# Message multiplication of a graph network kernel in two parts, with two semaphores

### What does this kernel compute?

```python
xl = (x @ W).reshape(N, H, C)
a_src = jnp.sum(xl * att_src[None], axis=-1)
a_dst = jnp.sum(xl * att_dst[None], axis=-1)
e = jax.nn.leaky_relu(a_src[src] + a_dst[dst], NEG_SLOPE)
m = jax.ops.segment_max(e, dst, num_segments=N)
m = jnp.where(jnp.isfinite(m), m, 0.0)
ex = jnp.exp(e - m[dst])
denom = jax.ops.segment_sum(ex, dst, num_segments=N)
alpha = ex / (denom[dst] + 1e-16)
out = jax.ops.segment_sum(alpha[:, :, None] * xl[src], dst, num_segments=N)
```

### What does the change do?

In layers 1 to 3 the multiplication of a chunk is done by two instructions, on tiles 0 to 5 and on tiles 6 to 12. The first increments a new semaphore, `first_messages`, the second the old one, `messages`. GpSimd's gathers wait for the first before tile 0 and for the second before tile 6 (in all layers), and so do the sums of layers 1 to 3 on TensorE. In layer 0 both semaphores are incremented together.

```diff
+    FIRST = 6
...
+        first_messages = chunk_sem("messages_of_first_tiles_ready")
...
             def edges(l, c, b, h, early=False):
                 pool.wait_ge(idx_loaded[b], 16 * (PAIRS * l + h + 1))
                 if not early:
-                    pool.wait_ge(messages, past(l, c - 2))
+                    pool.wait_ge(first_messages, past(l, c - 2))
                 pool.sem_inc(gather_paced, 1)
                 for t in range(K):
+                    if t == FIRST and not early:
+                        pool.wait_ge(messages, past(l, c - 2))
+                        pool.sem_inc(gather_paced, 1)
                     nc.gpsimd.indirect_dma_start(
...
                     if l == 0 and k in (0, 4, 8, 12):
                         pe.wait_ge(hidden[k // 4], past(0, c))
+                    if l and k == FIRST:
+                        pe.wait_ge(messages, past(l, c))
...
-                pe.wait_ge(messages, past(l, c))
+                pe.wait_ge(first_messages, past(l, c))
                 if l == 1:
                     pe.wait_ge(maxf_kept, gpast(l, c))
                 sums(l, c, b, SW if l == 1 else MW, None)
...
                 dve.wait_ge(pre_added[3], past(0, c))
+                dve.sem_inc(first_messages, 1)
                 dve.sem_inc(messages, 1)
...
                 dve.wait_ge(wgt_turned, gpast(l, c))
-                tt(msg[:, b, :, 0:MW].rearrange("p k (h f) -> p k h f", h=H),
-                   G[:, b, :, 0:MW].rearrange("p k (h f) -> p k h f", h=H),
-                   ps_wgt.rearrange("p (h k) -> p k h", h=H).unsqueeze(3).to_broadcast([P, K, H, FW]),
-                   ALU.mult).then_inc(messages, 1)
+                for k0, k1, done_with in ((0, FIRST, first_messages), (FIRST, K, messages)):
+                    tt(msg[:, b, k0:k1, 0:MW].rearrange("p k (h f) -> p k h f", h=H),
+                       G[:, b, k0:k1, 0:MW].rearrange("p k (h f) -> p k h f", h=H),
+                       ps_wgt.rearrange("p (h k) -> p k h", h=H)[:, k0:k1, :].unsqueeze(3)
+                       .to_broadcast([P, k1 - k0, H, FW]), ALU.mult).then_inc(done_with, 1)
```

### Where does the old version spend its time?

One profiled execution on the slowest core, in us unless ns is written; L12 is line 12 of the kernel. 1 busy time (PEld: TensorE's weight loads), 2 busy tenths in 40 slices (PEclk: granted clock), 3 DMA queues, 4 the chain that ended last, 5 costly groups with the idle time before them and its releaser, 6 DMA issues.

```text
span 8718.0 us, 141280 instructions
## 1 busy us (share of the span) xinstructions
PE 6423.1 (74%) x41611; PEld 5772.8 (66%) x41612; DVE 5149.0 (59%) x13620; ACT 2061.7 (24%) x7255; POOL 6270.1 (72%) x6594
## 2 busy tenths in 40 slices
PE   6777777777677777777677777777766777777775
PEld 6777777775566666666566666666655666666664
DVE  4333333345666666666676666666666666666666
ACT  2222222223322222222132222222222222222222
POOL 5777777775677777777557777777756777777774
PEclk8888888888888888888768888888877888888886
DMA  4222232232222222222232222222222222222221
GB/s 118 78 78 80 78 80 78 78 80 71 72 66 68 67 69 68 68 67 69 58 85 69 69 69 69 70 69 69 70 64 72 69 70 69 69 70 69 70 69 50
DMA packets 425593, 625.68 MB, mean 72 GB/s; under 512 B 189754, under 2 KB 305737, under 8 KB 425285
## 3 DMA queue, kind: packets, MB, share of 16 engines
q0 software_dynamic: 206336, 462.61, 19.8%
q1 hardware_dynamic: 218910, 160.84, 6.9%
q10 hardware_dynamic: 296, 1.65, 0.1%
HBM read 598.03 MB, written 26.58 MB: 72 GB/s over the span
## 4 chain that ended last, share of the span: by engine, by line
POOL 40%; issue 22%; PE 18%; DVE 12%; DMA 4%; DVEq 3%; ACT 1%; SPq 0%; POOLq 0%; ACTq 0%
POOL G L568 39%; PE ps L760 8%; PE ps L713 5%; DMA G<-rows,idx 3%; DVE msg L1356 2%; DVE acc L1263 2%; DVEq L1237 2%; DVE memb L1183 1%; PE ps L781 1%; DVE acc L1253 1%; DVE shared L1310 1%; DVE shared L1318 1%; PE ps L732 1%; PE ps L735 1%; DVE shared L1311 1%
## 5 line engine op out<-in xcount | busy, mean ns | idle before, releaser
L568 POOL DMA_INDIRECT G<-rows,idx x6448 | 6128.7, 950 | 2075.6 <-issue 1920.0
L760 PE MATMUL ps<-membT,shared 128*104 128x128 f32 x9672 | 1872.4, 371 | 2.2 <-ACT membT L925 2.2
L713 PE MATMUL ps<-msg,memb 128*128 128x136 f32 (+2 forms) x12896 | 1702.2, 291 | 98.9 <-DVE msg L1356 95.8
L760 PEld LDWEIGHTS ps<-membT,shared 128*104 128x104 f32 x9672 | 1710.3, 249 | 20.1 <-issue 3.0
L713 PEld LDWEIGHTS ps<-msg,memb 128*128 128x128 f32 x12896 | 1619.4, 199 | 125.3 <-issue 65.8
L1183 DVE TENSOR_TENSOR memb<-rel,ps 128x768 f32<-128x768 f32 x1488 | 1044.2, 730 | 1091.0 <-PE ps L713 1084.3
L1263 DVE TENSOR_TENSOR acc<-acc,ps 128x136 f32 (+2 forms) x3472 | 1024.1, 295 | 563.8 <-DVE acc L1263 361.3
L732 PE MATMUL ps<-shared,membT 128*128 x3224 | 742.8, 317 | 496.7 <-DVE msg L1276 449.5
L703 PE MATMUL ps<-ident,memb 128*128 128x128 f32 x6448 | 991.7, 292 | 131.4 <-DVE memb L1183 103.6
L925 ACT ACTIVATE membT<-ps 128x512 f32<-128x512 f32 x1984 | 948.0, 505 | 43.9 <-PE ps L703 39.7
L703 PEld LDWEIGHTS ps<-ident,memb 128*128 128x128 f32 x6448 | 769.6, 149 | 263.4 <-issue 157.5
(11 more groups left out here) (182 smaller groups left out, 4552.0 us busy)
## 6 DMA issues: line engine op xcount, KB each, us to landing
G<-rows,idx POOLq DMA_INDIRECT x6448
shared<-marks_all SPq DMA_DIRECT2D x372, 156.0 KB
shared<-in_edge_attr SPq DMA_DIRECT2D x124, 256.0 KB
shared<-in_edge_attr SPq DMA_DIRECT2D x124, 160.0 KB
rows<-msg SPq DMA_DIRECT2D x36, 288.0 KB, 2.7
idx<-in_src SPq DMA_DIRECT2D x496, 6.5 KB
xrows<-msg SPq DMA_DIRECT2D x24, 256.0 KB, 2.2
memb<-xrows SPq DMA_DIRECT2D x24, 256.0 KB, 3.1
```

What stands on the lines that cost most here:

```text
L568: nc.gpsimd.indirect_dma_start(G[:, b, t, 0:rows[l].shape[1]], None, rows[l], bass.IndirectOffsetOnAxis(idx[:, b, t:t + 1], 0)).then_inc(g ...
L713: last = mm(ps_sum[k // 2][:, 0:width], memb[:, b, k * P:(k + 1) * P], msg[:, b, k, 0:width], start=k % 2 == 0, stop=k % 2 == 1 or k == K - 1)
L760: last = mm(ps_sc[b][0:JH, :], adz[:, k // 2, K - 1 - k:K - 1 - k + JH], membT[:, k, :], start=k == 0, stop=False)
```

### How long did it take before?

| | |
|---|---|
| time, median of three | 8715.66 us |
| the profiled execution, its time / its span | 8719.76 us / 8718.0 us |
| TensorE matmuls busy | 6423.1 us (74%) |
| VectorE busy | 5149.0 us (59%) |
| ScalarE busy | 2061.7 us (24%) |
| GpSimd busy | 6270.1 us (72%) |
| the gathers (L568) on GpSimd, 6448 of them | 6128.7 us, 950 ns each |
| idle on GpSimd before them, all / of it issue | 2075.6 us / 1920.0 us |
| the message multiplication (L1356), 372 of them | 742.7 us, 1997 ns each |

### What did the forecast say?

GpSimd's gathers were taken as the floor, reached in layers 2 and 3, with layer 1 50 us above it in a loop through TensorE and VectorE. Gain 30 us less 5 us: 8716 - 25 = 8691 us, between 8668 and 8717.

### What happened to the run time?

The edit saved 0.5% of the run time.

The kernel after takes 8675.96 us, the median of eight runs (8671.33 to 8679.78), against 8715.39 us of the kernel before, measured beside it: a ratio of 0.995 with a 95% interval of 0.994 to 0.9961, so 39.4 us less. The profiled execution after has a span of 8667.9 us, 50.1 us under the one of before; it took 8669.7 us, a little less than each of the eight, so the 39.4 us of the medians are the difference to explain.

The account below looks back on a forecast made before the run.

Parts of the forecast that it names:

- Layers 2 and 3 cannot gain, as the gathers run without a gap: Layers 2 and 3, GpSimd: 400 gathers in 500 us, 1.25 us each, are the floor; starting six earlier gives nothing.
- The additional wait and increment on GpSimd cost nothing: GpSimd before tile 6: the extra pair costs nothing, its wait being met some 7 us before it is reached.
- the way to 8740 us: Rival: extra wait and increment cost GpSimd some 0.1 us in 496 chunks, layer 1 gains 25 us; slower given 0.07.
- Layer 1 can win at most 50 us, down to its gathers' pace: Layer 1: its 124 chunks lie 50 us above the gathers' floor, all that the change can win.
- GpSimd's stall for the messages is a symptom; the loop runs from the messages through the sums, the scores and VectorE: Layer 1: GpSimd's 51.1 us stall is no cause; an earlier start of the sums shortens the loop.
- The sums start 0.5 us earlier where TensorE waited, 30 us in 124 chunks: Layer 1, TensorE: sums starting after six tiles remove its wait, 25.8 us over 108 chunks, 30 us for 124.
- The second multiplication costs 5 us, mostly in time that VectorE would idle: VectorE: the second multiplication costs perhaps 0.1 us a chunk, mostly in idle time; 5 us taken off the gain.
- The net of 25 us forecast: Whole kernel: 30 us gain from earlier sums in layer 1, less 5 us for the second multiplication.

### Why was the prediction right, and where a step of it was off?

The main cause of the outcome, 39.4 us less, is that TensorE starts the sums of layer 1 after the first of two multiplications. These early sums save time in two ways: they shorten the loop of each ordinary chunk, and fewer chunks fall into a stretch in which TensorE is granted a low clock. With the cut alone the kernel took 8766.5 us; with the cut and early gathers 8763.6 us; with the cut and early sums 8686.6 us; with all three 8676.0 us. So the early sums are worth about 80 us, the cut costs 47 us, and the early gathers give 3 us without the early sums, which is within the spread of the runs, and some 6 to 11 us with them. Between the kernel before and the one after, the traces of layer 1 show a chunk shorter by 0.35 us on average: 0.16 us in ordinary chunks (16.35 and 16.19 us) and 0.19 us because 5 of 109 chunks are over 18.5 us long instead of 12 of 107.

- *Layers 2 and 3 cannot gain, as the gathers run without a gap.* Right: 400 gathers in 500 us before and after, and within 2.1 us the same time for a layer's gathers. The kernels of all the experiments, from 8664 to 8766 us, have 2017.6 to 2023.0 us there.
- *The additional wait and increment on GpSimd cost nothing.* Right: with them layer 2 still has 400 gathers in 500 us. So the way to 8740 us, which rested on them, did not come.
- *Layer 1 can win at most 50 us, down to its gathers' pace.* Right as a bound: its gathers took 2066.0 us before and 2027.8 us after, and 2017.7 us in the fastest kernel.
- *GpSimd's stall for the messages is a symptom; the loop runs from the messages through the sums, the scores and VectorE.* Right, and this step carried the forecast. With the cut in place, early gathers beside a full wait ahead of the sums took 8763.6 us against 8766.5 us, and early sums beside a full wait ahead of the gathers 8686.6 us; yet GpSimd's stall of 51.1 us had looked like the place to save.
- *The sums start 0.5 us earlier where TensorE waited, 30 us in 124 chunks.* The mechanism was right: they start 0.68 us earlier in the chunks at full clock (0.59 us before the messages' end instead of 0.09 us after it) and 0.06 us earlier in the 63 of 110 chunks where TensorE was still busy with the scores products (the small products that bring the targets' scores to the edges) at half clock. With the cut in place the early sums take ordinary chunks from 16.37 to 16.14 us, 29 us in 124, as forecast. What the term lacked is the rest of their 80 us: 9 of 109 chunks are long instead of 27 of 105.
- *The second multiplication costs 5 us, mostly in time that VectorE would idle.* This is the step that failed. The pair is busy 0.06 us longer a chunk than the single instruction, 7 us in 124, but the cut alone costs 46.7 us. Some 42 us of that are chunks of 19.2 us in place of 16.4, 27 of 105 instead of 12 of 107, in which TensorE's granted clock is 0.68. In the change as it stands the early sums more than take this back: 5 long chunks of 109 are left.

The net of 25 us forecast and 39 us measured hides that both terms were too small, 80 us of gain against 30 and 47 us of cost against 5; that their difference came out near was in part luck. What the sum lacked was TensorE's clock. The windows of before had it at 0.83 to 0.85 in layer 1, and the sum has no term for it. It is a part of the loop: with the cut alone it was 0.80, with eight matmuls added to the same kernel where TensorE is idle 0.96, no chunk was long any more, and the time went from 8766.5 to 8664.0 us. Why a shift of the messages by hundredths of a microsecond lowers the clock stays open. The Trainium skill, on the page "TensorE: Matmul & The Clock Gate", in "Part 1: The HAM clock gate", says that the throttled state is the default and that activity releases it, with 1.2 and 2.4 GHz as the two states. The trace agrees: sixteen of the scores products take 3.74 us in a stretch granted 0.50 and 2.00 us in one granted 1.00, and more activity raised the share of full clock.

### What carries over to other kernels?

Where two engines hand work to each other in a loop, cut the producer's instruction for the engine that the loop passes through, not for the one with the largest stall in the table; and price the cut by a run of its own, as the net of two large terms looks like a small one. Read the granted clock of the stretch in question before adding up durations: if it is well below 1.0 in a loop that TensorE is part of, a few matmuls in its idle time are a test of two lines; here, on the kernel with the cut alone, they were worth 102 us, more than the change. Whether they help without the cut is not shown. A loop just above the pace of another engine has only that distance to win, here 50 us.

### What did the runs show of the hardware that was not expected?

- TensorE was granted 0.84 in layer 1 of the kernel before and 0.80 with the cut alone, so a third to two fifths of that time at half clock, though it was never idle for more than 1.94 us at a stretch (2400 to 4200 us of both) and its matmuls were busy 76% of the time (1360 of 1800 us before). About 2 us of matmuls more in a chunk of 16.3 us brought the clock from 0.80 to 0.96.
- The loop can lock to the clock's changes: with the cut alone, groups of four chunks of 68.25 us repeat to within some hundredths of a microsecond, in 90 of 102 spans of four. Three small memsets, which moved the end of the messages by 0.02 us a chunk, cost 24.1 us; the cut, which moved it by 0.06 us, cost 46.7 us.
- A small memset ahead of a multiplication on VectorE, with a trace duration of 0.065 us, delayed the end of the multiplication by nothing measurable (2.04 us after the transpose of the weights, 2.03 us without it).
